# Attention scores of both heads of a pair on half the array's rows each, in three passes, with score tiles in a ring of five PSUM banks

## The chip, the cores and the metric

The kernel runs on all 8 cores of one Trainium2 chip. Each core does two of the sixteen sequences, with no traffic between cores. The metric is the device time of one launch in microseconds (us), that of the slowest core.

## The reference

All inputs are float32. `x` is 16 x 512 x 128.

```python
x = x + 0.5 * ffn(layernorm(x))          # mixture of 8 experts, top 2
x = x + attn(layernorm(x))
x = x + 0.5 * ffn(layernorm(x))

def attn(x):                             # 16 heads of 64
    qkv = einsum('bsm,qhdm->bqhsd', x, W_qkv)
    # the first 32 of 64 dims of Q and K are rotated:
    # qk * cos + rotate_half(qk) * sin
    scores = einsum('bhqd,bhkd->bhqk', Q, K)
    scores = where(causal, -inf, scores) / sqrt(64)
    out = einsum('bhqk,bhkd->bhqd', softmax(scores), V)
    return einsum('bsh,dh->bsd', out, W_o)

def ffn(x):
    probs = softmax(x @ Wr); topk_p, topk_i = top_k(probs, 2)
    # sum over the two chosen experts e of p_e * (x @ Wi[e]) @ Wo[e]
```

## The kernel before

A core holds everything in SBUF. A sequence has 512 tokens in four tiles of 128 (`QT`). After a prologue (first expert layer of the first sequence, splitting of weights), a loop runs over the two sequences `b` and in each over eight head pairs `p`; an epilogue finishes the last sequence. The programs of the engines are written out by hand, one loop per engine with the same `b`, `p`, and every engine takes its instructions in order, waiting on semaphores. What belongs to no pair (values `V`, expert products `Y1` and `Y2`, output projections `O`, transposes and logits of the layernorms `T` and `L`) is hung into the slots mid, post, end and late of a pair by the table `EXTRAS`; the vector work of layernorms and routing sits at places a to f by the table `VECTOR`. These extras, the projections `Q` and `K` and the spread denominators `R` share two PSUM banks in turn, in the order of `whole_order`.

Precision near float32 at the fast matmul rate comes from splitting: a float32 tile is written as a high part in the rounded format fp32r and a low part, the difference, also fp32r; a product is hi·hi + hi·lo + lo·hi.

For one pair, from projection to output:

- `project` (PE, three matmuls of 512 columns per name) for pair p+2. The bank holds 128 rows, 64 per head.
- `rotate` (DVE): two multiplications from the bank by sine and cosine tables for each of Q and K, into `rot`; then `swap_halves` (DVE), a shuffle within `rot`; then `sum_rotated` (POOL), an addition.
- `high_k`, `high_q` (ACT) round to fp32r: K once over 128 rows, Q once for each head over its 64 rows. `low_k`, `low_q` (POOL) subtract, in the same three pieces.
- `place` (SP): six DMAs per pair put copies at the other 64 rows, so that `K_both` of a head has its high part on one half of the rows and its low part on the other, and `Q_hi` the same high part on both. `Q_lo` has zeros on the rows of the other head.
- `scores` (PE), for one head at a time on all 128 rows: two matmuls for each tile of queries i, of (i+1)·128 columns: Q_hi against K_both is hi·hi + hi·lo, Q_lo against K_both is lo·hi. The tiles of a head are in three units [3], [2, 0], [1], in three fixed banks.
- `maxima` (DVE) adds the causal mask, finds the row minimum of the negated scores and writes `probs`; `exps` (ACT) exponentiates in place and sums; `turn_probs` (PE) makes ten 128x128 transposes of a head, once all its exponentials are done, into pieces of three banks; `copy_pt` (ACT) copies them to `probsT`.
- `weigh_values` (PE), float32: both heads of the pair side by side, each on 64 columns of the array. `spread_den` (PE), `copy_r` (ACT), `normalise` (DVE) divide.

The two heads of a pair follow each other: scores of head h+1 are issued ahead of the transposes of head h, on PE and in the same sense on ACT and DVE. The first pair of the first sequence has no split parts: its scores are plain float32 matmuls on 64 rows (L512), one head after the other.

## Time and profile before

| what | us |
|---|---|
| median of 3 runs | 277.23 |
| lowest and highest of them | 273.13, 284.08 |
| the profiled execution | 274.89 |
| its span on the slowest core (core 2) | 271.6 |
| spans of the eight cores | 267.8 to 271.6 |
| PE busy in the span | 240.7 (89%) |
| DVE busy | 204.8 (75%) |
| ACT busy | 184.8 (68%) |
| POOL busy | 152.1 (56%) |

The profile is of one execution. Its span runs from the first to the last instruction of the slowest core; the 3.3 us between span and time lie around it and are the same for any version. Busy time of PE includes modelled ends of matmuls that overlap their successors, so intervals between starts are the better measure of what an instruction costs there. PE has two lines, its matmuls (PE) and its loads of weights (PEld), one load for each matmul.

### The profile page before, as it was taken

What the parts mean: (1) busy time and instruction counts of PE and PEld (TensorE: products, weight loads), DVE (VectorE), ACT (ScalarE), POOL (GpSimd) and SP (SyncE); (2) the same over time, 40 slices, a digit from 0 to 9 for tenths busy, and PEclk for the clock granted to TensorE, in tenths of its full rate; (3) what the DMA queues carried; (4) which work ended last, traced back from release to release, by engine and by line L of the source; (5) the groups of instructions that cost most, each with busy time, mean ns of one, the idle gap of its engine ahead of it and who ended that gap; (6) DMA issues with size and microseconds to landing.
All of it is one profiled execution on the core that took longest, in us unless ns stands there. A gap on an engine that the chain in (4) does not pass through costs nothing.

```text
span 271.6 us, 4703 instructions; the slowest of 8 cores (267.8 to 271.6 us)
## 1 busy us (share of the span) xinstructions
PE 240.7 (89%) x1405; PEld 185.2 (68%) x1405; DVE 204.8 (75%) x681; ACT 184.8 (68%) x503; POOL 152.1 (56%) x143
## 2 busy tenths in 40 slices
PE   6995859989997999987999999697999969999980
PEld 4784525666875696955878697576879747877860
DVE  2597463789899696999877589878888993661696
ACT  1256117458967676787898887789897959872733
POOL 5035896534375849986656547344653744504474
PEclk9999775699998999999999999889999988999996
DMA  5990001303150403231413404031514313100011
GB/s 119 308 291 3 0 2 40 77 0 82 39 116 3 95 21 70 51 87 31 116 43 76 100 18 116 4 92 26 117 23 97 77 43 80 36 4 0 0 32 45
DMA packets 11528, 17.51 MB, mean 64 GB/s; under 512 B 2032, under 2 KB 4336, under 8 KB 11376
## 3 DMA queue, kind: packets, MB, share of 16 engines
q1 hardware_dynamic: 10944, 17.02, 25.3%
q10 hardware_dynamic: 560, 0.20, 0.3%
q8 instruction: 11, 0.18, 0.3%
q14 instruction: 13, 0.11, 0.1%
HBM read 4.89 MB, written 0.52 MB: 20 GB/s over the span
## 4 chain that ended last, share of the span: by engine, by line
PE 48%; DVE 13%; ACT 8%; issue 3%; DVEq 0%
PE banks L556 10%; PE banks L534 10%; PE banks L587 5%; PE banks L517 5%; ACT probs L767 5%; PE banks L515 4%; ACT probsT L779 3%; PE banks L567 3%; PE banks L476 2%; PE banks L395 2%; PE banks L480 2%; PE banks L477 2%; DVE X L1062 2%; DVE probs L1139 1%; PE banks L388 1%
## 5 line engine op out<-in xcount | busy, mean ns | idle before, releaser
L1139 DVE CUSTOM_DVE_ANT_0 probs<-banks,causal 128x512 f32<-128x512 f32 (+3 forms) x128 | 57.2, 488 | 31.4 <-PE banks L517 24.8
L767 ACT ACTIVATE probs<-probs,negmax 128x512 f32<-128x512 f32 (+3 forms) x128 | 70.6, 557 | 14.2 <-DVE negmax L1139 14.0
L779 ACT ACTIVATE probsT<-banks 128x512 f32<-128x512 f32 (+1 forms) x96 | 47.0, 522 | 26.4 <-PE banks L534 25.8
L1313 POOL TENSOR_TENSOR rot<-rot 128x512 f32<-128x512 f32 x30 | 38.6, 1286 | 40.1 <-DVE rot L1098 38.9
L534 PE MATMUL banks<-ident,probs 128*128 128x128 f32 x320 | 45.3, 293 | 4.3 <-ACT probs L767 4.3
L515 PE MATMUL banks<-K_both,Q_hi 128*128 128x512 f32 (+1 forms) x120 | 42.1, 351 | 2.6 <-DVE negmax L1139 2.3
L534 PEld LDWEIGHTS banks<-ident,probs 128*128 128x128 f32 x320 | 37.9, 150 | 5.4 <-ACT probs L767 5.0
L556 PE MATMUL banks<-probsT,V 128*64 128x512 f32 (+3 forms) x256 | 38.1, 440 | 0.0
L517 PE MATMUL banks<-K_both,Q_lo 128*128 128x512 f32 (+1 forms) x120 | 36.3, 327 | 0.0
L556 PEld LDWEIGHTS banks<-probsT,V 128*64 128x64 f32 x256 | 17.0, 137 | 22.6 <-issue 19.9
L1325 POOL TENSOR_TENSOR K_lo<-rot,K_hi 128x512 fp32r<-128x512 f32 x15 | 19.3, 1284 | 23.4 <-issue 21.5
L515 PEld LDWEIGHTS banks<-K_both,Q_hi 128*128 128x128 f32 x120 | 23.0, 192 | 6.7 <-issue 3.0
L767 ACT ACTIVATION_READ_ACCUMULATOR probs<-probs,negmax 128x1 f32 x128 | 24.7, 193 | 0.0
L517 PEld LDWEIGHTS banks<-K_both,Q_lo 128*128 128x128 f32 x120 | 23.3, 194 | 1.6
L395 PE MATMUL banks<-Q_lo 128*128 128x512 f32 x69 | 20.9, 456 | 2.8 <-POOL Q_lo L1412 2.6
L1335 POOL TENSOR_TENSOR Q_lo<-rot,Q_hi 64x512 fp32r<-64x512 f32 x15 | 19.1, 1275 | 7.3 <-ACT Q_hi L811 6.9
L1098 DVE STREAM_SHUFFLE rot<-rot 128x512 f32<-128x512 f32 x30 | 20.9, 739 | 0.0
L1341 POOL TENSOR_TENSOR Q_lo<-rot,Q_hi 64x512 fp32r<-64x512 f32 x15 | 19.4, 1295 | 2.2
L1088 DVE TENSOR_TENSOR rot<-banks,tables 128x512 f32<-128x512 f32 x28 | 19.1, 681 | 0.3 <-PE banks L480 0.3
L395 PEld LDWEIGHTS banks<-Q_lo 128*128 128x128 f32 x69 | 14.7, 221 | 6.4 <-POOL Q_lo L1412 2.6
L1089 DVE TENSOR_TENSOR rot<-banks,tables 128x512 f32<-128x512 f32 x28 | 19.0, 679 | 0.0
L811 ACT ACTIVATE Q_hi<-rot 64x512 fp32r<-64x512 f32 x30 | 18.7, 624 | 0.4
(116 smaller groups left out, 458.0 us busy)
## 6 DMA issues: line engine op xcount, KB each, us to landing
K_both<-K_hi SPq DMA_DIRECT2D x30, 128.0 KB, 2.3
K_both<-K_lo SPq DMA_DIRECT2D x30, 128.0 KB, 2.3
Q_hi<-Q_hi SPq DMA_DIRECT2D x30, 128.0 KB, 2.3
wn<-in_L_attn_W_qkv_dram SPq DMA_DIRECT2D x1, 1024.0 KB, 8.7
probsT<-in_L_ffn_Wi_dram SPq DMA_DIRECT2D x2, 256.0 KB, 4.4
probsT<-in_L_ffn_Wo_dram SPq DMA_DIRECT2D x2, 256.0 KB, 6.9
wn<-in_L_attn_W_qkv_dram SPq DMA_DIRECT2D x1, 512.0 KB, 11.2
WoT<-in_L_attn_W_o_dram SPq DMA_DIRECT2D x1, 512.0 KB, 11.5
```

The lines of the kernel that those rows point to most:

```text
L395: pe.matmul(o, Q_lo[:, 0, 0, 0:P], Q_lo[:, 0, 1, :], start=True, stop=True)
L515: pe.matmul(flat[:, at:at + n], Q_hi[:, r, a, q], K_both[:, r, a, 0:n], start=first_of_unit, stop=False, skip_group_check=True)
L517: mm = pe.matmul(flat[:, at:at + n], Q_lo[:, r, a, q], K_both[:, r, a, 0:n], start=False, stop=(i == SCORE_UNITS[u][-1]), skip_group_check ...
L534: mm = pe.transpose(flat[:, col:col + P], probs[:, h % 2, at:at + P], ident[:, :])
L556: mm = pe.matmul(banks[a * DK:(a + 1) * DK, O_BANK, j * P:S], V[:, j, hd * DK:(hd + 1) * DK], probsT[:, a, at:at + S - j * P], start=(n == ...
L767: ex = act.activation(probs[:, h % 2, cols], probs[:, h % 2, cols], ACT.Exp, scale=-1.0, bias=negmax[:, h % 2, i:i + 1], accum_out=den[:, ...
L779: act.activation(probsT[:, h % 2, at:at + n], flat[:, PROBT_COL[u]:PROBT_COL[u] + n], ACT.Copy).then_inc(pt_copied, 1)
L1098: dve.stream_shuffle(rot[:, r, n + 1, :], rot[:, r, n + 1, :], mask=swap).then_inc(turned_half, 1)
L1139: mx = dve.tensor_tensor_reduce(probs[:, h % 2, cols], flat[:, cols], causal[:, S - (i + 1) * P:S], -1.0, 3e38, ALU.add, ALU.min, negmax[: ...
L1313: pool.tensor_tensor(rot[:, r, n, :], rot[:, r, n, :], rot[:, r, n + 1, :], ALU.add).then_inc(qk_sum, 1)
L1325: pool.tensor_tensor(K_lo[:, :], rot[:, r, 2, :], K_hi[:, :].bitcast(F32), ALU.subtract).then_inc(low_done, 1)
L1341: pool.tensor_tensor(Q_lo[OWN[1], r, 1, :], rot[OWN[1], r, 0, :], Q_hi[OWN[1], r, 1, :].bitcast(F32), ALU.subtract).then_inc(qk_done, 1)
```

## The change

**Scores.** `place`, `K_both` and all its DMAs go. `qk_hi` and `qk_lo` hold Q and K side by side, 64 rows for each head. For each tile of queries there are three passes (hi·hi, hi·lo, lo·hi) and in each pass one matmul for head 0 on rows 0 to 63 and one for head 1 on rows 64 to 127, into two different banks. So 24 matmuls on 64 rows stand where 16 on 128 rows stood. The first pair has one float32 matmul per tile and head, in the same alternation.

**Banks.** A unit of one head takes one bank of a ring of five, `UNIT_BANKS`, six units in a pair (`unit_no`). The transposes of a unit go back into the bank its scores were in, so a bank is free when `copy_pt` has copied them. `scores` waits for the copy of the unit that was in that bank five units earlier. `turn_probs` and `copy_pt` work by unit, and unit [2, 0] is copied by two ACT instructions for each head instead of one.

**Parts.** `high_qk` rounds Q and K of a pair in one ACT instruction of 1024 columns, `low_qk` subtracts in one POOL instruction of 1024 columns. `rotate` is one multiplication and one shuffle, both from the bank; the multiplication by the sine moves to POOL (`sum_rotated`). `rot` has three buffers instead of two. `A1` of the table `VECTOR` moves from place c to e. The bodies of all engines are written anew for this order: units 0, 1, 2 of both heads, with unit 2 transposed in the next pair.

```diff
-                    def scores(b, h, units, start=False):
...
-                                pe.matmul(flat[:, at:at + n], Q_hi[:, r, a, q], K_both[:, r, a, 0:n],
-                                          start=first_of_unit, stop=False, skip_group_check=True)
-                                mm = pe.matmul(flat[:, at:at + n], Q_lo[:, r, a, q], K_both[:, r, a, 0:n],
-                                               start=False, stop=(i == SCORE_UNITS[u][-1]), skip_group_check=True)
+                    def scores(b, p, u):
...
+                        taken_before = unit_no(pair, u, 1) - len(UNIT_BANKS)
+                        if taken_before >= 0:
+
+                            pe.wait_ge(pt_copied, taken_before + 1)
+                        for i in UNITS[u]:
+                            at, n, q = SCORE_AT[i], (i + 1) * P, slice(i * P, (i + 1) * P)
+                            hi, lo = qk_hi[:, pair % 2], qk_lo[:, pair % 2]
+                            passes = [(hi, hi), (hi, lo), (lo, hi)] if pair else [None]
+                            for n_, parts in enumerate(passes):
+                                for a in range(2):
+                                    if pair:
+                                        left, right = parts[0][OWN[a], 0, q], parts[1][OWN[a], 1, 0:n]
...
+                    def high_qk(b, sh, p):
...
+                        act.activation(qk_hi[:, k % 2, :, :], rot[:, r, 0:3:2, :], ACT.Copy).then_inc(parts_high, 1)
...
-                        dve.tensor_tensor(rot[:, r, n + 1, :], o, tables[:, n + 1, :], ALU.mult).then_inc(rotated, 1)
-                        dve.tensor_tensor(rot[:, r, n, :], o, tables[:, n, :], ALU.mult).then_inc(shared_read_dve, 1)
...
+                        dve.tensor_tensor(rot[:, r, n, :], o, tables[:, n, :], ALU.mult)
+                        dve.stream_shuffle(rot[:, r, n + 1, :], o, mask=swap).then_inc(shared_read_dve, 1)
...
+                        pool.tensor_tensor(rot[:, r, n + 1, :], rot[:, r, n + 1, :], tables[:, n + 1, :], ALU.mult
+                                           ).then_inc(sin_done, 1)
...
+                        pool.wait_ge(parts_high, k)
+                        pool.tensor_tensor(qk_lo[:, k % 2, :, :], rot[:, r, 0:3:2, :], qk_hi[:, k % 2, :, :].bitcast(F32),
+                                           ALU.subtract).then_inc(parts_low, 1)
```

The order of PE's work in a pair is now, as its body has it:

```diff
+                            scores(b, p, 0)
                             if started:
-                                turn_probs(b, 0 if h else -1, (h - 1) % H)
-                            scores(b, h, (2,), not started)
+                                turn_probs(b, sh, pp, 2)
+                                if more:
+                                    project(b, nsh, pn, ("Q",))
                             run(extras(p, "mid", first, last), b)
+                            scores(b, p, 1)
                             if started:
-
                                 if more:
-                                    project(b, nsh, pn)
+                                    project(b, nsh, pn, ("K",))
                                 weigh_values(b, sh, pp, first and p == 1)
+                            turn_probs(b, 0, p, 0)
+                            if started:
                                 spread_den(b, sh, pp)
+                            scores(b, p, 2)
                             run(extras(p, "post", first, last), b)
-
-                            scores(b, h + 1, (0, 1))
-                            turn_probs(b, 0, h, not started)
-                            scores(b, h + 1, (2,))
+                            turn_probs(b, 0, p, 1, (0,))
                             run(extras(p, "end", first, last), b)
+                            turn_probs(b, 0, p, 1, (1,))
```

On PE in a pair in the middle of the first sequence, before: the scores of one head (L515, L517), the ten transposes of the head before it (L534), its last tile, then an expert product.

```order
L515 MATMUL banks<-K_both,Q_hi 128x512
L517 MATMUL banks<-K_both,Q_lo 128x512
L515 MATMUL banks<-K_both,Q_hi 128x384
L517 MATMUL banks<-K_both,Q_lo 128x384
L515 MATMUL banks<-K_both,Q_hi 128x128
L517 MATMUL banks<-K_both,Q_lo 128x128
L534 MATMUL banks<-ident,probs 128x128 x10
L515 MATMUL banks<-K_both,Q_hi 128x256
L517 MATMUL banks<-K_both,Q_lo 128x256
L388 MATMUL banks<-M_hi,xT_hi 128x512
```

The same place now, from the values' product (L532) on: eight transposes (L515 is now the transpose), the denominators, the last unit of both heads in three passes (L501, x2 is one matmul for each head), and then the transposes of unit [2, 0].

```order
L532 MATMUL banks<-probsT,V 64x512 x2
L532 MATMUL banks<-probsT,V 64x384 x2
L532 MATMUL banks<-probsT,V 64x256 x2
L532 MATMUL banks<-probsT,V 64x128 x2
L515 MATMUL banks<-ident,probs 128x128 x8
L543 MATMUL banks<-ident,inv_wide 128x128 x4
L501 MATMUL banks<-qk_hi 128x256 x2
L501 MATMUL banks<-qk_lo,qk_hi 128x256 x2
L501 MATMUL banks<-qk_hi,qk_lo 128x256 x2
L515 MATMUL banks<-ident,probs 128x128 x8
```

The scores have moved from two places per pair of 8 matmuls each to three places of 6, 12 and 6, and the transposes from ten at a time to 4, 8 and 8 (or 4 and 4 around an extra).

On ACT in a pair without extras, before: exponentials (L767), the rounding of K (L803) and of Q (L811), the copies of transposes (L779).

```order
L779 ACTIVATE probsT<-banks 128x512 x2
L767 ACTIVATE probs,den<-probs,negmax 128x512
L803 ACTIVATE K_hi<-rot 128x512
L767 ACTIVATE probs,den<-probs,negmax 128x384
L767 ACTIVATE probs,den<-probs,negmax 128x128
L767 ACTIVATE probs,den<-probs,negmax 128x256
L811 ACTIVATE Q_hi<-rot 64x512 x2
L788 ACTIVATE R<-banks 128x512
L779 ACTIVATE probsT<-banks 128x256
```

Now (L767 is the wide rounding, L743 the exponentials, L755 the copies):

```order
L755 ACTIVATE probsT<-banks 128x2x128 x2
L767 ACTIVATE qk_hi<-rot 128x1024
L743 ACTIVATE probs,den<-probs,negmax 128x512 x2
L743 ACTIVATE probs,den<-probs,negmax 128x384
L743 ACTIVATE probs,den<-probs,negmax 128x128
L743 ACTIVATE probs,den<-probs,negmax 128x384
L743 ACTIVATE probs,den<-probs,negmax 128x128
L755 ACTIVATE probsT<-banks 128x4x128 x2
L775 ACTIVATE R<-banks 128x512
L743 ACTIVATE probs,den<-probs,negmax 128x256 x2
L755 ACTIVATE probsT<-banks 128x3x128
L755 ACTIVATE probsT<-banks 128x128
```

The copies of unit [2, 0] now stand behind the exponentials of the last unit, and the rounding stands ahead of all exponentials of the pair.

## Rows read from the trace of the kernel before

**Rows 1.** The page, part 1: busy time of each engine, its share and its instructions.

```profile
PE 240.7 (89%) x1405; PEld 185.2 (68%) x1405; DVE 204.8 (75%) x681; ACT 184.8 (68%) x503; POOL 152.1 (56%) x143
```

**Rows 2.** Stretches, core 2: width, busy PE PEld DVE ACT POOL, PE clock, DMA share, GB/s.

```profile
38.00:50.00 12.00, 11.84 (x24) 6.65 (x25) 5.28 (x26) 5.15 (x14) 7.45 (x7) 0.50 0.26 61
90.00:119.00 29.00, 28.91 (x196) 22.60 (x196) 23.99 (x72) 21.10 (x59) 23.50 (x25) 1.00 0.28 64
119.00:125.00 6.00, 3.48 (x24) 2.81 (x23) 5.92 (x26) 4.29 (x13) 4.11 (x4) 1.00 0.38 87
170.00:182.00 12.00, 9.71 (x53) 7.27 (x53) 9.83 (x32) 10.06 (x27) 4.69 (x4) 0.86 0.13 29
```

**Rows 3.** Timeline of PE, the scores of one head: start, length, instruction, count.

```profile
131.47 0.48 PE L515 MATMUL banks<-K_both,Q_hi 128*128 128x512 f32 x1
131.78 0.39 PE L517 MATMUL banks<-K_both,Q_lo 128*128 128x512 f32 x1
132.01 0.34 PE L515 MATMUL banks<-K_both,Q_hi 128*128 128x384 f32 x1
132.19 0.35 PE L517 MATMUL banks<-K_both,Q_lo 128*128 128x384 f32 x1
...
132.55 1.28 PE L534 MATMUL banks<-ident,probs 128*128 128x128 f32 x10
133.58 0.36 PE L515 MATMUL banks<-K_both,Q_hi 128*128 128x256 f32 x1
...
133.91 1.95 PE L587 MATMUL banks<-WoT,OT 128*128 128x128 f32 x16
```

**Rows 4.** Timeline of PE and PEld around the values' product.

```profile
128.43 0.40 PE L480 MATMUL banks<-xT_lo,W_hi 128*128 128x512 f32 x1
128.75 0.14 PEld L556 LDWEIGHTS banks<-probsT,V 128*64 128x64 f32 x2 [0.36 <-issue]
128.75 2.37 PE L556 MATMUL banks<-probsT,V 128*64 128x512 f32 x16
131.06 0.66 PE L567 MATMUL banks<-ident,inv_wide 128*128 128x128 f32 x4
132.51 1.08 PEld L534 LDWEIGHTS banks<-ident,probs 128*128 128x128 f32 x10
```

**Rows 5.** Waits of PE, longest in total: us, times, longest.

```profile
PE banks L408 <- DVE xn L956: 5.5, 3, 3.0
PE banks L534 <- ACT probs L767: 4.3, 5, 1.2
```

**Rows 6.** Timeline of PE in the first pair.

```profile
38.16 4.60 PE L512 MATMUL banks<-OT 64*128 64x512 f32 x8 [3.05 <-DVE OT L1125]
42.70 0.79 PE L388 MATMUL banks<-W_hi,xT_hi 128*128 128x512 f32 x1
45.55 3.78 PE L512 MATMUL banks<-OT 64*128 64x512 f32 x6
```

**Rows 7.** Groups by shape: count, busy us, mean ns, idle before.

```profile
L779 ACT ACTIVATE probsT<-banks 128x512 f32<-128x512 f32 x64 | 34.9, 591 | 2.7 <-PE banks L534 2.2
L811 ACT ACTIVATE Q_hi<-rot 64x512 fp32r<-64x512 f32 x30 | 18.7, 624 | 0.4
L767 ACT ACTIVATE probs<-probs,negmax 128x256 f32<-128x256 f32 x32 | 16.0, 499 | 0.0
L779 ACT ACTIVATE probsT<-banks 128x256 f32<-128x256 f32 x32 | 12.3, 385 | 23.7 <-PE banks L534 23.7
L1088 DVE TENSOR_TENSOR rot<-banks,tables 128x512 f32<-128x512 f32 x28 | 19.1, 681 | 0.3 <-PE banks L480 0.3
L1313 POOL TENSOR_TENSOR rot<-rot 128x512 f32<-128x512 f32 x30 | 38.6, 1286 | 40.1 <-DVE rot L1098 38.9
```

**Rows 8.** The page, part 6: one of three kinds of `place`'s DMAs, us to landing.

```profile
K_both<-K_hi SPq DMA_DIRECT2D x30, 128.0 KB, 2.3
```

More of the change, by code:

```diff
@@ L158, in reader_of @@
 def reader_of(unit):
-    kind, b, p = unit
-    if kind in ("Q", "K") and (b, p) == (0, 1):
-        return "act"
-    return READER.get(kind, "dve")
+    return READER.get(unit[0], "dve")
 class Banks:
@@ L521, in turn_probs @@
[L521 to L535 removed]
+                        elif u == 0:
+                            pe.wait_ge(parts_low, pair)
@@ L1458, in body @@
-                            for slot in ("post", "end", "late"):
-                                run(extras(p, slot, first, last), b, last and p == NPAIR - 1 and slot == "late")
+                            sh1, p1 = after(p, 1)
+                            roots(b, p, "a", first, last)
+                            if started and not (last and sh1):
+                                low_qk(b, sh1, p1)
+                            if not started:
+                                sum_rotated(0, 0, 1, 0)
+                                low_qk(0, 0, 1)
+                            elif more:
+                                sum_rotated(b, nsh, pn, 0)
@@ L1460, in body @@
+                            run(extras(p, "late", first, last), b, last and p == NPAIR - 1)
                             roots(b, p, "ef", first, last)
```

386 lines of the change are left out of this document (148 added, 238 removed).

## The prediction

> **What bounds the kernel now.** I read the busy shares first, then stretches of the trace, then the timeline of one pair. PE leads with 240.7 us of 271.6 [rows 1], but a busy share is an average, so the stretches decide. From 90 to 119 us, more than two pairs, PE is busy for 28.91 of 29.00 us at the full clock [rows 2]: there the time is the sum of PE's work, and whatever other engines save is worth nothing. From 119 to 125 PE works for 3.48 us of 6.00 and DVE for 5.92 [rows 2]: a layernorm's chain on DVE and POOL sets the time. The same happens about once per layernorm and routing stage; the waits of PE for `xn` are 5.5 us in total and those of the transposes for exponentials 4.3 us [rows 5]. Around 170 to 182 the clock's mean is 0.86 after such a wait [rows 2]. So most pairs are bound by PE's work, a few by DVE's chain. The first pair is a case of its own: PE is full from 38 to 50 us at clock 0.50, which is the lower level of 1.2 GHz [rows 2, 6], after 3.05 us of idleness.
>
> **PE's work on scores, the main term.** The sum is made against the profiled execution, 274.89 us, which lies 2.3 us below the median shown. Before, one head costs from 131.47 to 132.55 and from 133.58 to 133.91, together 1.41 us [rows 3]; a pair 2.82 us. A matmul of 512 columns takes 0.23 from start to start (131.78 to 132.01), one of 384 takes 0.18 [rows 3]. A small matmul can't be shorter than its weight load; ten transposes with ten loads of 128 columns take 1.03 us from 132.55 to 133.58 [rows 3, 4], so about 0.10 to 0.11 each.
>
> Now a pair has twelve passes: three each of 512, 384, 256 and 128 columns, with two matmuls in each, one for each head. If the two run side by side the streaming is 3 x (0.23 + 0.18 + 0.11 + 0.11) = 1.89 us. No row shows two halves of the rows in use at once. The nearest is the product with the values, where the two heads have half of the columns each [rows 4]: 16 matmuls in 2.31 us (128.75 to 131.06), two for each of 512, 384, 256 and 128 columns per head. A float32 matmul is recorded twice and takes two cycles per column each time: in the first pair 1280 x 2 x 2 / 1.2 GHz = 4.27 us of the 4.54 that one head takes [rows 6]. At 2.4 GHz that makes 2.13 us for one head and 4.27 for two in turn. So they run side by side, and both first weight loads start together (two in 0.14 us). I take the same for rows.
>
> The switch between the whole array and halves of it has a price. Around the values' product it can be read: the matmul ahead starts at 128.43 and would be followed at 128.66, the product starts at 128.75, that is 0.09 lost, and its 2.31 us are 0.18 more than 2.13 [rows 4]. So 0.27 us for each excursion. For scores the first load has 128 columns instead of 64, some 0.04 more: 0.31. There are three excursions per pair (units 0, 1, 2), 0.93 us. The sum is 1.89 + 0.93 = 2.82 us: exactly what it was. Besides, the transposes now stand in smaller groups between fp32r matmuls, and the first fp32r matmul behind a transpose or a float32 one is 0.08 late (0.31 instead of 0.23 at 131.47 [rows 3]); there are about two more such places per pair. Over 15 pairs I get 15 x 0.16 = **+2.4 us**. The bounds: excursions for 0.09 only (just the entry) give 2.16 + 0.16 per pair, -7.5 us; two weight loads in turn in each pass give 12 x 0.22 = 2.64 instead of 1.89, +11.3 us on top of +2.4.
>
> A rule of the Trainium skill speaks against the change here. After TensorEngine Tiling (Array Packing), Key Properties, changing the tiling mode (not just the tile) drains the engine. The idle 0.36 us of PEld ahead of the values' loads agrees [rows 4]. The same page, Theoretical Speedup, states up to 2x for a contraction of at most 64; by that alone a pair would save 2.82 - 1.89 = 0.93 us, 14 us in all, and the three drains are what stands against it.
>
> **The other engines' work.** DVE: two multiplications of 0.60 from start to start (681 ns long [rows 7]) leave per pair, some 1.2 us. ACT: three roundings of 0.62 [rows 7] become one of 1024 columns, about 1.0, so 0.6 to 0.8 less; the copies become eight instead of six, about +0.2. POOL: it loses three subtractions and gains one of double width and two multiplications, 1286 ns for each 512 columns [rows 7]: from 5 x 1.29 = 6.4 to 6 x 1.29 = 7.7 us per pair. It was busy for 23.50 of 29 us in the densest stretch [rows 2] and would have some 26.6 there. The six DMAs (2.3 us to land [rows 8]) go; they ran beside two pairs of lead and no wait of PE of any size is for them, so **0 us**. In the PE-bound pairs the relief is hidden entirely. In the DVE-bound ones it shortens the way to the next maxima. Of the 9.8 us of [rows 5] I expect 2 us back, **-2.0 us** (bounds 0 and -5): most is a layernorm whose chain (statistics, POOL's power, `xn`, transpose) has the same length, and on POOL it now also stands behind the wide subtraction of 2.6 us.
>
> **The new wait.** Unit 0 of the next pair needs the bank of unit [2, 0] of head 0, which is free after its copy. On ACT this copy stands behind the exponentials of the last unit, and those behind the maxima. The chain from the start of unit 2's scores: scores 0.65, maxima 0.5 with its start, two exponentials 2 x 0.5 [rows 7], copies of 384 and 128 columns 0.65, about 0.1 for signals at each of three steps: 3.1 us. PE has in this time the scores of 0.65 and eight transposes of 0.82, so 1.6 us must be filled by extras in post, end and late. Only in pair 2 of the second sequence (none) and pair 5 (one product of 0.7) are there too few: 1.6 + 0.9 = **+2.5 us**. Queued behind the waiting matmul are the rest of the pair's PE work and with it all.
>
> **The first pair.** Its scores take 4.54 us for one head (38.16 to 42.70) at the half clock and about as much for the other [rows 6]; side by side one head's worth, 4 us, is saved on PE. But what ends this stage is the next layernorm's chain: now the Q of pair 1 is rotated by DVE behind the first maxima, its bank holds up the second value product by a microsecond, and POOL takes the power for the layernorm only after the wide subtraction, which waits for the wide rounding, which waits for exponentials of unit 1. Step by step that comes to within 1 us of the time before. I take **-0.5 us** (bounds +1 and -4).
>
> **The end.** Ten transposes with 1.03 us [rows 3] ahead of the last values' product become four: **-0.6 us**.
>
> **Sum**: 274.9 + 2.4 - 2.0 + 2.5 - 0.5 - 0.6 = 276.7 us. I round my forecast to 276.5, within 1% of the execution profiled and of the median.
>
> **The rivals.**
>
> *Rows are cheaper than columns* (faster). The excursions cost only what the entry costs: -7.5 instead of +2.4, and extras fill the ring's waits: 276.7 - 9.9 = 266.8, with -2 to -3 if DVE's relief counts more: 265. For it: the drain falls in part in time that a weight load would take anyway. Against: the one kind of excursion that the trace has costs 0.27 [rows 4]. Chance 0.26.
>
> *ACT's order and POOL's load decide* (slower). The copies that free banks stand behind six exponentials and a rounding which itself waits for POOL. With my chain of 3.1 us one extra more or less in a pair decides. If ACT is late by 1 us in 10 of 15 pairs, because unit 1's exponentials (2 us, ahead of the copy that unit 2 of the scores waits for) end after PE's value product, the time is 276.7 + 10 = 286.7. It decides once ACT's work from a pair's first copy to the exponentials of unit 1 (0.7 + 1.0 + 1.4 + 2.0 with the maxima's lead of 0.7) exceeds PE's up to unit 2 (about 7.6 us); it is 5.8 in a plain pair, longer where a layernorm stands between. Chance 0.17.
>
> *Weights set the pace* (slower). Two loads of a pass go one behind the other: +11.3 us, 288. Against it stand the two loads that start together [rows 4]. Chance 0.08.
>
> *Weights don't load under a running half* (slower). Each of twelve passes then shows its load of 0.11: 1.3 us per pair, +20 us, 296. The row against it: in the values' product 16 matmuls need no more than 0.18 us beyond their streaming, so loads ran beneath matmuls of the same columns [rows 4]. By TensorE: Matmul & The Clock Gate, Part 3, LDWEIGHTS overlaps with matmuls in flight only when the row group differs, which would give this case; the trace disagrees for columns. Chance 0.04.
>
> **How the numbers follow.** My own case (270.5 to 282) has 0.45. The range must leave out no more than 0.2: down to 265 takes in most of the first rival, up to 289 the second and third. A measurement of this kernel tells about 2% from no change (the three runs spread more). Faster by over 2% is the first rival and a little of my case: 0.28. Slower by over 2%: the three others and a rest of mine, 0.30. Within 2%: 0.42.
>
> **What would show it.** In the timeline after, two L501 matmuls of a pass start within a few ns of each other and passes of 512 columns follow at 0.22 to 0.23; if at 0.43, they don't share the array. Unit 0 with its excursion should take 1.0 us, unit 1 1.2, unit 2 0.65. PE's wait of L501 for ACT's copies L755 should stand at 2 to 4 us in total, not 10. DVE's busy time should fall by some 18 us, ACT's by 6 to 10, POOL's rise by 19. I am wrong if excursions cost under 0.2 or over 0.4 us, or if ACT's copies appear among PE's longest waits in most pairs.

## The result: slower by 4.8%

The kernel after takes 286.5 us, median of 4 runs (285.9 to 301.69, the highest in an execution in which one die ran at a lower clock, which the ratio leaves out); the kernel before, on the same chip, 275.4 us, median of 4 runs (the table of before has three of them). The ratio is 1.0477, with a 95% interval of 1.0448 to 1.0506. The forecast was 276.5 us, next to no change. The time lies inside the range of 265 to 289 and next to the 286.7 of the second rival, but the likeliest case, 270.5 to 282, was wrong.

The profiled execution took 285.9 us, and its slowest core, core 1, spans 284.1 us, against 271.6 before. The page, part 1 (it answers to [rows 1]):

```profile
PE 243.2 (86%) x1525; PEld 174.8 (62%) x1525; DVE 194.2 (68%) x625; ACT 172.3 (61%) x503; POOL 160.6 (57%) x139
```

PE's busy time grew by only 2.5 us, DVE and ACT became freer by 10.6 and 12.5, POOL busier by 8.5. The span grew by 12.5 us, and no engine is nearer to its limit. So it is PE's time without work that grew, by 10.0 us. The waits of PE, in total us, times, longest (they answer to [rows 5]):

```profile
PE banks L501 <- ACT probsT L755: 20.3, 9, 5.6
PE banks L401 <- DVE xn L912: 4.1, 2, 3.0
PE banks L501 <- DVE rot L1070: 3.4, 1, 3.4
```

The first row is new: the scores wait for ACT's copies out of a bank that the ring of five gives them next. One of its nine, 3.25 us, stands in the first pair. The third row is what became of the 3.05 of before [rows 6]. The other 17.1 us of the first row are in the body, the pairs after the first. Against them stand waits that are gone or shorter: the 4.3 of the transposes, 1.4 of those for `xn` [rows 5], and two kinds of the kernel before that [rows 5] leaves out:

```profile
PE banks L515 <- DVE negmax L1139: 2.3, 4, 1.0
PE banks L408 <- ACT V L755: 2.3, 1, 2.3
```

That leaves 6.8 us more of waiting in the body. What the body lost beyond this is work that takes longer: the scores in every pair, and everything that PE does at the lower clock level behind a wait. Both are read below.

Where they stand is seen when the pairs are timed from the start of one values' product to the next, read from the timelines of both kernels. Before, the fifteen intervals are 11.9, 14.8, 13.9, 12.2, 12.7, 10.8, 11.8, 12.9, 14.9, 10.8, 10.8, 11.7, 13.0, 10.5 and 11.3 us; after, 11.7, 17.0, 14.1, 12.7, 15.8, 11.2, 11.7, 13.4, 18.5, 10.9, 11.2, 12.1, 14.4, 10.9 and 10.5. The second, fifth, ninth and thirteenth grew by 2.2, 3.1, 3.6 and 1.4, together 10.3 of the 11.9 us. These are the four pairs in which VectorE (DVE) has work of place "b": gates, or a layernorm's statistics or `xn`. The other eleven grew by 1.6 in all. The remaining 0.6 us of the span lie ahead of the first values' product. The cores differ in single intervals by a microsecond or more; by the medians of the eight cores the four grew by 3.5, 2.2, 4.1 and 2.0, so the place of the loss does not hang on the core shown.

**One such pair, engine by engine.** The timeline of PE in the kernel after (start, length, instruction, count, idle time before it):

```profile
78.82 0.60 PE L543 MATMUL banks<-ident,inv_wide 128*128 128x128 f32 x4
83.03 0.58 PE L501 MATMUL banks<-qk_hi 64*128 64x256 f32 x2 [3.62 <-ACT probsT L755]
...
83.97 1.97 PE L515 MATMUL banks<-ident,probs 128*128 128x128 f32 x8
85.59 0.78 PE L381 MATMUL banks<-M_hi,xT_hi 128*128 128x512 f32 x1
```

The timeline of ACT in the same stretch:

```profile
80.43 0.61 ACT L743 ACTIVATE probs<-probs,negmax 128x384 f32<-128x384 f32 x1 [4.43 <-DVE negmax L1083]
...
82.41 1.05 ACT L755 ACTIVATE probsT<-banks 128x512 f32<-128x512 f32 x2
```

And that of DVE:

```profile
76.02 0.19 DVE L962 TENSOR_REDUCE total<-expo 128x4 f32<-128x32 f32 x1
...
77.08 1.23 DVE L971 TENSOR_TENSOR taken<-rank,rank_table 128x32 f32<-128x32 f32 x1
...
78.63 1.07 DVE L983 TENSOR_TENSOR gate<-chosen,inv_total 128x32 f32<-128x32 f32 x1
79.63 0.54 DVE L1083 CUSTOM_DVE_ANT_0 probs<-banks,causal 128x384 f32<-128x384 f32 x1
```

Read from the bottom: DVE works on the gates from 76.02 to 79.63 and only then on unit 1's maxima. ACT idles 4.43 us for these. The copy of unit 0's bank (82.41), whose input had been ready since the transposes ahead of 78.82, stands behind unit 1's four exponentials on ACT. Unit 2 of the scores takes the bank that this copy frees, so PE waits 3.62 us. And then it runs slowly: the eight transposes take 1.62 us from start to start (83.97 to 85.59) with a granted clock of 0.50, the lower level, from 83.0 to 88.4, where a pair without a wait has 0.93 (139.36 to 140.29, next fence) at 1.00. In the ninth interval the wait is 5.64 us. The other two waits are of 1.93 and 3.89 us; behind each of the four the mean granted clock is below 0.8 for some microseconds.

**The scores themselves** do what was forecast. PE in a pair that waits for nothing, kernel after (it answers to [rows 3]):

```profile
138.28 0.60 PE L543 MATMUL banks<-ident,inv_wide 128*128 128x128 f32 x4
138.81 0.39 PE L501 MATMUL banks<-qk_hi 64*128 64x256 f32 x2
...
139.36 1.09 PE L515 MATMUL banks<-ident,probs 128*128 128x128 f32 x8
140.29 1.95 PE L563 MATMUL banks<-WoT,OT 128*128 128x128 f32 x16
142.17 0.50 PE L501 MATMUL banks<-qk_hi 64*128 64x512 f32 x2
142.51 0.40 PE L501 MATMUL banks<-qk_lo,qk_hi 64*128 64x512 f32 x2
142.74 0.41 PE L501 MATMUL banks<-qk_hi,qk_lo 64*128 64x512 f32 x2
143.07 0.66 PE L515 MATMUL banks<-ident,probs 128*128 128x128 f32 x4
...
144.36 0.44 PE L501 MATMUL banks<-qk_hi 64*128 64x384 f32 x2
...
145.36 0.50 PE L469 MATMUL banks<-xT_hi,W_hi 128*128 128x512 f32 x1
145.70 0.40 PE L470 MATMUL banks<-xT_hi,W_lo 128*128 128x512 f32 x1
```

Two matmuls of 512 columns, one for each head, pass in 0.23 us (142.51 to 142.74): they run side by side. Unit 2 takes 0.55 us, unit 0 0.90, unit 1 1.00, together 2.45. Each entry is paid on the neighbours besides: the 16 products of `WoT` take 1.88 us (140.29 to 142.17) instead of 1.70 (133.91 to 135.61 before), the four spread sums 0.53 instead of 0.41 [rows 3, 4], and the fp32r matmul behind unit 1 takes 0.34.

### The profile page after: what moved, and what is told of

Read it like the earlier page. It is cut to its first block, busy times and chain, and to the rows that moved or that the text cites. A ratio compares the mean times of both kernels' runs of the same rounds, so it can differ in the third digit from the quotient of the medians.

```text
span 284.1 us, 4715 instructions; the slowest of 8 cores (282.1 to 284.1 us)
## 1 busy us (share of the span) xinstructions
PE 243.2 (86%) x1525; PEld 174.8 (62%) x1525; DVE 194.2 (68%) x625; ACT 172.3 (61%) x503; POOL 160.6 (57%) x139
## 4 chain that ended last, share of the span: by engine, by line
PE 64%; DVE 14%; ACT 11%; issue 5%; POOL 5%; DVEq 0%; POOLq 0%; ACTq 0%
PE banks L501 13%; PE banks L515 12%; PE banks L532 9%; ACT probs L743 6%; PE banks L563 5%; PE banks L388 4%; PE banks L381 4%; PE banks L382 3%; PE banks L383 3%; DVE probs L1083 3%; PE banks L469 2%; ACT probsT L755 2%; POOL W_lo L1325 2%; DVE xn L912 2%; PE banks L470 2%
## 5 line engine op out<-in xcount | busy, mean ns | idle before, releaser
L743 ACT ACTIVATE probs<-probs,negmax 128x512 f32<-128x512 f32 (+3 forms) x128 | 70.4, 553 | 37.6 <-DVE negmax L1083 37.6
L755 ACT ACTIVATE probsT<-banks 128x512 f32<-128x512 f32 (+3 forms) x128 | 47.3, 430 | 30.4 <-PE banks L515 30.2
L1261 POOL TENSOR_TENSOR qk_lo<-rot,qk_hi 128x1024 fp32r<-128x1024 f32 x15 | 35.7, 2383 | 46.7 <-ACT qk_hi L767 46.5
L515 PE MATMUL banks<-ident,probs 128*128 128x128 f32 x320 | 50.6, 298 | 0.0
L1248 POOL TENSOR_TENSOR rot<-rot,tables 128x512 f32<-128x512 f32 x30 | 38.4, 1281 | 18.4 <-DVE rot L1043 17.5
L515 PEld LDWEIGHTS banks<-ident,probs 128*128 128x128 f32 x320 | 38.2, 151 | 12.8 <-issue 10.1
L501 PE MATMUL banks<-qk_hi 64*128 64x512 f32 (+3 forms) x120 | 24.1, 396 | 17.2 <-ACT probsT L755 17.1
L532 PE MATMUL banks<-probsT,V 128*64 128x512 f32 (+3 forms) x256 | 38.0, 439 | 0.1
L532 PEld LDWEIGHTS banks<-probsT,V 128*64 128x64 f32 x256 | 17.0, 136 | 22.4 <-issue 19.6
L501 PEld LDWEIGHTS banks<-qk_hi 64*128 64x128 f32 x120 | 11.6, 189 | 29.7 <-ACT probsT L755 23.0
L743 ACT ACTIVATION_READ_ACCUMULATOR probs<-probs,negmax 128x1 f32 x128 | 24.2, 189 | 0.0
L1042 DVE TENSOR_TENSOR rot<-banks,tables 128x512 f32<-128x512 f32 x30 | 20.6, 688 | 2.8 <-PE banks L473 2.8
L1043 DVE STREAM_SHUFFLE rot<-banks 128x512 f32<-128x512 f32 x30 | 22.2, 740 | 0.0
L388 PE MATMUL banks<-zeros 128*128 128x512 f32 x69 | 20.0, 440 | 1.3 <-POOL zeros L1330 1.3
L1274 POOL TENSOR_TENSOR Z<-Z 128x512 f32<-128x512 f32 x8 | 10.5, 1318 | 18.8 <-DVE Z L999 17.2
L501 PE MATMUL banks<-qk_hi,qk_lo 64*128 64x512 f32 (+3 forms) x120 | 20.2, 330 | 0.0
L501 PE MATMUL banks<-qk_lo,qk_hi 64*128 64x512 f32 (+3 forms) x120 | 20.1, 329 | 0.0
L469 PE MATMUL banks<-xT_hi,W_hi 128*128 128x512 f32 x32 | 15.9, 498 | 1.7 <-issue 1.5
```

What stands on the lines that cost most here:

```text
L388: pe.matmul(o, zeros[:, 0:P], zeros[:, :], start=True, stop=True)
L469: pe.matmul(o, W_hi[:, w, cols], xT_hi[""][:, :], start=True, stop=False)
L501: mm = pe.matmul(unit_bank(pair, u, a)[:, at:at + n], left, right, start=(i == UNITS[u][0] and n_ == 0), stop=ends, skip_group_check=True)
L515: mm = pe.transpose(unit_bank(pair, u, a)[:, to:to + P], probs[:, a, at:at + P], ident[:, :])
L532: mm = pe.matmul(banks[a * DK:(a + 1) * DK, O_BANK, j * P:S], V[:, j, hd * DK:(hd + 1) * DK], probsT[:, a, j, j * P:S], start=(j == 0), st ...
L743: ex = act.activation(probs[:, a, cols], probs[:, a, cols], ACT.Exp, scale=-1.0, bias=negmax[:, a, i:i + 1], accum_out=den[:, p % 2, i, a: ...
```

## The experiments

All are edits of the kernel after, but for two of the kernel before, and ratios are against the kernel before on the same chip. The theory by then: **vector work of place "b" ahead of unit 1's maxima holds ACT's queue, and through it the bank that unit 2 needs; POOL's longer instructions stretch that work, and the clock falls behind each wait.** The rivals: PE's halves cost more than seen; ACT's order alone is at fault; the wide subtraction on POOL is too late.

**1. Place "b" behind unit 1's maxima.**

```diff
-                            own(b, p, "b", first, last)
                             maxima(b, p, 1)
                             if started and more:
                                 rotate(b, nsh, pn, 2)
+                            own(b, p, "b", first, last)
```

> The changed kernel with the vector work of place b (layernorm and gates) moved behind the maxima of unit 1 and the rotation of K on DVE, and its counterpart on POOL likewise. Theory of the queue (the four long waits of unit 2's scores, 3.62, 1.93, 5.64 and 3.89 us, come from maxima of unit 1 that stand behind this work, the exponentials behind the maxima and the bank's copy behind the exponentials): 275 to 281 us, PE's wait of L501 for L755 falls from 20.3 us to under 9, the mean clock rises from 0.92 to at least 0.935. Rival (the row passes and their switches cost the time on PE): 285 to 287, as before the move. Second rival (DVE and POOL simply have too much work in these pairs, in whatever order): the wait moves to unit 0 or to xn and the time stays within 2 us of 286.

Measured: 282.74 us, 1.036 [1.0334, 1.0386]. The direction is right, the size below the expected, and the clock of the profiled core rose to 0.924, not 0.935. Waits of PE:

```profile
PE banks L501 <- ACT probsT L755: 10.2, 6, 3.2
PE banks L401 <- DVE xn L912: 6.8, 2, 3.9
```

Half of the new wait is gone, and of unit 2's four long waits none over 0.4 us is left. But in two of these pairs a wait for unit 0's bank came in their place (2.20 us in the first of them, at 85.22), the waits for `xn` grew from 4.1 us, and one of 4.0 for a copy of `V` by ACT came up. So the second rival of the expectation is right on where the wait goes, though the time fell by more than its 2 us. Experiment 6 shows why late work alone helps little.

**2. The copy of unit 0 ahead of unit 1's exponentials on ACT.**

```diff
+                            copy_pt(b, 0, p, 0)
                             exps(b, p, 1)
                             if not started:
                                 high_qk(b, nsh, pn)
-                            copy_pt(b, 0, p, 0)
```

> The changed kernel with ACT's copies of unit 0's transposes moved ahead of the exponentials of unit 1, so that the bank for unit 2 no longer depends on unit 1's maxima. Theory of the queue: the waits of L501 unit 2 for L755 vanish (under 4 us left), but in plain pairs unit 1's exponentials now start only when PE has transposed unit 0, some 2 us later, and PE waits for them at its transposes L515: about 1 us in each of 10 pairs. In sum 278 to 286. Rival (PE's own work): no wait worth naming changes and the time stays at 286.

Measured: 295.26 us, 1.081 [1.0792, 1.0829], a miss. Waits of PE:

```profile
PE banks L515 <- ACT probs L743: 16.9, 21, 3.6
```

The wait for the bank fell to 2.6 us as meant, and a dearer one took its place, 21 times: the exponentials now stand behind a copy that itself waits for PE's transposes. Thirteen of the fifteen intervals grew against the kernel before. ACT's order is better as the change has it; what stands ahead of it on DVE is the fault.

**3. All passes of one head, then all of the other,** in each tile (the loops over heads and passes exchanged).

> The changed kernel with all passes of head 0 ahead of those of head 1 in each tile of queries, so that no two matmuls in a row use different halves of the rows (the first pair too). If two halves run side by side, a pair's scores cost 1.6 to 1.9 us more than now: 15 x 1.7 less what falls into waits of PE, plus 4 us in the first pair at the half clock: 300 to 315 us. If they do not share the array anyway (rival for the whole loss), it stays at 286.

Measured: 286.9 us, 1.0502 [1.0483, 1.0522], no change, a miss. PE's timeline:

```profile
141.32 0.50 PE L501 MATMUL banks<-qk_hi 64*128 64x512 f32 x2
141.66 0.40 PE L501 MATMUL banks<-qk_lo,qk_hi 64*128 64x512 f32 x2
...
142.22 0.66 PE L515 MATMUL banks<-ident,probs 128*128 128x128 f32 x4
```

The six matmuls still take 0.90 us in three steps, and the two of `qk_hi` start within 0.01 us of each other (one row, x2), though two other matmuls stand between them in the program. So the edit did not make what it meant, halves in turn, and it prices nothing; it shows that the order inside a tile doesn't matter. The expectation read an unchanged time as a sign that the halves don't share the array; the steps of 0.23 us for two matmuls of 512 columns (141.66 to 141.89 here, too) speak against that. The rule of the Trainium skill (TensorE: Matmul & The Clock Gate, Part 3, The mechanism) that matmuls start and end strictly in program order is not what this trace records.

**4. The wide subtraction on POOL as two of 512 columns.**

```diff
-                        pool.tensor_tensor(qk_lo[:, k % 2, :, :], rot[:, r, 0:3:2, :], ..., ALU.subtract)
+                        for n in range(2):
+                            pool.tensor_tensor(qk_lo[:, k % 2, n, :], rot[:, r, 2 * n, :], ..., ALU.subtract)
```

> The changed kernel with POOL's wide subtraction of 1024 columns as two of 512. Theory that a POOL instruction in progress holds up small DVE instructions (xn took 2.49 us beside the wide subtraction, 0.34 at its least): the first xn beside it falls from 2.49 to about 1.3 us, the total of PE's waits falls by 1 to 2 us, the time is 284 to 286. If the length of a single POOL instruction doesn't matter: 286 to 287, xn as long as before.

Measured: 287.42 us, 1.0537 [1.0513, 1.0561], a miss, slightly slower if anything. The wait for ACT's copies is 20.9 us, the intervals are those of the change to 0.3 us. The first step of the expectation came true: the longest `xn` fell from 2.49 to 1.42 us. But with one more POOL instruction in the stretch all four `xn` are now stretched instead of three, and together they take 5.19 us instead of 5.31. So how POOL's work is cut up is not the cause; its sum may be, and experiment 5 asks for that.

**5. The multiplication with the sine back on DVE,** as before the change: two multiplications from the bank and a shuffle in place, POOL only sums.

> The changed kernel with the multiplication by the sine back on DVE (two multiplications and a shuffle in place, as in the kernel before) and the sum alone left on POOL: 2.56 us per pair less on POOL, 1.2 us more on DVE. Theory that POOL's instructions hold up DVE's (each of four xn took until a POOL instruction ended, 5.31 us for 1.4 us of work): xn in pair 1 of the second sequence falls to 3 to 4 us, the wait of unit 2 there from 5.64 to 4 us, and the total is 281 to 285. Rival (DVE's own busy time is what counts, so the move to POOL was right): DVE has 18 us more to do and the time is 287 to 291.

Measured: 284.31 us, 1.0383 [1.0288, 1.0478], inside the expected range, but the interval reaches up to the ratio of the change, so the gain by itself is not clear of noise. The parts moved as expected: the four `xn` of the ninth interval take 3.66 us instead of 5.31, and the wait there is 4.56 instead of 5.64. POOL is busy for 122.2 us instead of 160.6, DVE for 205.0 instead of 194.2; the wait for the copies is 18.5.

**6. Both: place "b" late and the sine on DVE.**

> The last kernel with place b moved behind the maxima of unit 1 as well, which alone gave 4 us. If the two causes are separate (order on DVE, and POOL's hold on xn), the gains add: 277 to 281. If moving b already removed what POOL's relief could give: 282 to 284.

Measured: 272.28 us, 0.9971 [0.9943, 0.9999], far below the expected. Alone, the two edits were worth 1.2 and 0.9 points of the ratio, the second within its noise; together 5.1. The wait for the copies is 9.8 us, and the four intervals are 12.1, 11.6, 14.0 and 12.3. Why they help each other is seen in the gates' rows. DVE in the kernel of experiment 1:

```profile
79.09 1.20 DVE L965 TENSOR_TENSOR rank<-row,col 128x32 f32<-128x32 f32 x1
...
80.32 1.31 DVE L971 TENSOR_TENSOR taken<-rank,rank_table 128x32 f32<-128x32 f32 x1
...
81.97 1.10 DVE L983 TENSOR_TENSOR gate<-chosen,inv_total 128x32 f32<-128x32 f32 x1
```

POOL in the same stretch of the same kernel:

```profile
78.95 1.28 POOL L1252 TENSOR_TENSOR rot<-rot 128x512 f32<-128x512 f32 x1
80.32 1.27 POOL L1248 TENSOR_TENSOR rot<-rot,tables 128x512 f32<-128x512 f32 x1
81.67 1.35 POOL L1252 TENSOR_TENSOR rot<-rot 128x512 f32<-128x512 f32 x1
```

Each stretched DVE instruction ends within 0.06 us of the end of POOL's (start and length added up): 80.29 and 80.23, 81.63 and 81.59, 83.07 and 83.02. The gates take 4.0 us, and with place "b" late it is unit 2's maxima that come late: ACT idles 2.67 us for them. DVE in the kernel of experiment 6:

```profile
78.96 0.17 DVE L965 TENSOR_TENSOR rank<-row,col 128x32 f32<-128x32 f32 x1
...
79.17 1.30 DVE L971 TENSOR_TENSOR taken<-rank,rank_table 128x32 f32<-128x32 f32 x1
...
80.80 0.19 DVE L983 TENSOR_TENSOR gate<-chosen,inv_total 128x32 f32<-128x32 f32 x1
```

Beside one POOL instruction instead of three, the gates take 2.1 us, and that fits. One edit moves the work to a place with room for some 2 us, the other makes it that short.

**7. Gates at place "c", statistics left at "b" ahead of unit 1's maxima, POOL's power first in its queue** (sine on DVE as well). The edit also moves the `xn` that follows the statistics from place "e" to "c", ahead of unit 2's maxima.

> Sine on DVE, and the layernorm and gates placed by what waits for them: the power of place b ahead of the wide subtraction on POOL, statistics of the next sequence ahead of unit 1's maxima on DVE (1.6 us), gates and xn behind the rotation of K, ahead of unit 2's maxima. Theory: in pair 5 of the first sequence the power stood 4 us behind POOL's subtraction and sums, so the interval to the next values' product falls from 15.8 to 13 us; in all 274 to 279. If POOL's queue is not what delays the layernorm: as the kernel with place b moved and the sine on DVE, within 1 us.

Measured: 276.75 us, 1.0115 [1.0031, 1.0199]: in the expected range, yet 1.4 points above experiment 6. The pair with the statistics is back at 15.8 us, though the power now comes ahead of POOL's subtraction. PE waits three times there: 1.11 us for unit 2's bank, behind the statistics; 1.01 for `xn`; and 1.77 for unit 0's bank, behind 2.61 us in which ACT idles for unit 2's maxima, since the four `xn`, 3.3 us long beside POOL, stand ahead of these. So an early power alone does not shorten that pair, and what stands on DVE ahead of both units' maxima sets its length; the run does not tell the price of the early statistics from that of the early `xn`, since it moved both.

**8. The waits kept, the clock held:** 12, 6, 20 and 14 matmuls of zeros ahead of the spread sums of the four pairs.

```diff
                         o = claim("R", b, sh, p)
+                        keep_warm(o, WARM_WAIT.get(pair_no(b, sh, p) + 1, 0))
```

> The changed kernel with matmuls on zeros put into PE's four longest waits for unit 2's bank (12, 6, 20 and 14 of 512 columns, into the denominators' bank, whose content they don't change since the transposes follow). The waits stay. Theory that a part of the loss is the clock, which fell to 1.2 GHz after each of these waits (eight transposes took 1.97 us instead of 1.09): mean clock 0.93 to 0.95 instead of 0.92, time 280 to 284. If the clock costs nothing there, because PE only waits less later: 286 to 288.

Measured: 282.59 us, 1.0321 [1.0225, 1.0417], as expected. The mean granted clock of the eight cores, from 0.92 to 0.934 before the edit, is now from 0.955 to 0.963, more than expected. PE's timeline in the first of these pairs:

```profile
78.94 3.00 PE L389 MATMUL banks<-zeros 128*128 128x512 f32 x12
...
83.52 0.38 PE L502 MATMUL banks<-qk_hi 64*128 64x256 f32 x2 [1.14 <-ACT probsT L757]
...
84.07 1.09 PE L516 MATMUL banks<-ident,probs 128*128 128x128 f32 x8
84.92 0.48 PE L382 MATMUL banks<-M_hi,xT_hi 128*128 128x512 f32 x1
```

Unit 2 starts no earlier (83.52), but the eight transposes take 0.85 us, not 1.62. The four intervals are 14.8, 15.2, 17.5 and 13.5 us, together 4.7 shorter. So about 4 of the 11 us lost are this aftermath of the waits.

**9. Zeros in experiment 6's short waits,** one pair too early.

> The kernel with late place b and the sine on VectorE, and in the two pairs of the second sequence where unit 2 of the scores still waits 0.74 and 0.29 us and unit 0 right behind it 1.25 and 1.81 us (values' product to values' product 13.1 and 12.1 us), three and two matmuls of zeros of 0.22 us ahead of the spread sums. They only cover waits. Theory (the half clock that follows such waits costs about as much as the waits): the rows of 183 to 187 us fall back to the full clock, worth 1.3 us there and up to 1 us at 220 us: 270.0 to 271.5 where the kernel without them has 272.3. Rival (the wait of unit 0 alone is enough to lower the clock): no change, within 0.5 us of it.

Measured: 272.89 us, 0.9967 [0.9937, 0.9996]: no change against experiment 6, outside the expected range. The pairs had been counted wrongly: the zeros ran one pair early, and the run doesn't test what it was meant to.

**10. The kernel before with all of place "b" late.**

> The kernel before with one edit: place b's vector work after the second head's first maxima instead of ahead of them. It asks whether the lateness of place b is a gain for itself or only mends what the change did. In the kernel before the two pairs with place b in the first sequence take 14.8 and 12.2 and the two of the second 14.9 and 10.8 us. Theory (the change made place b costly, since the exponentials of unit 1 and the copy behind them now hold up unit 2 of the scores; before, only one head's scores hung on it): little to gain, 0 to 2 us, 0.99 to 1.00 of the kernel before. Rival (place b held the kernel before up as well, so late b would carry both kernels): 3 to 5 us faster, 0.98 to 0.99.

Measured: 272.22 us, 0.996 [0.9945, 0.9976]: a gain, of the size that the theory allowed. But the intervals of the profiled core say more. (The expectation names two wrong pairs: the four with place "b" took 14.8, 12.7, 14.9 and 13.0 us.) The second, ninth and thirteenth went to 12.1, 12.8 and 10.8; the fifth, with the statistics, grew to 15.4, as `xn` came too late: PE waits 3.00 us for it at 124.03. The fifteen together are 3.1 us shorter. And once the DMAs are in the way: PE waits 1.16 us for a copy of `Q_hi` at 186.13.

**11. The zeros of experiment 9 where they belong:** `{10: 3, 13: 1}` in place of `{9: 3, 12: 2}`.

> As the kernel with late place b, the sine on VectorE and zeros ahead of two spread sums, but the zeros stand where the last run's trace shows they were meant to: in that one they came a pair too early (at 165.4 us, where they covered 0.7 of a wait of 0.97, and at 203 us, where nothing waited). Now three in the pair whose unit 2 waits 0.74 and whose unit 0 waits 1.25 us behind it, one in the pair with 0.29 and 1.81 us. Theory (short waits one behind the other cost the clock, so that filling the first saves the second's aftermath): the passes of 183 to 187 us at 0.22 us instead of 0.35, 1.3 us, and up to 1 at 221 us: 0.992 to 0.995 of the kernel before. Rival (the longer second wait is enough): level with the kernel without zeros, 0.997.

Measured: 271.38 us, 0.9924 [0.9899, 0.9949], as expected, though the interval overlaps with that of experiment 9. PE's timeline in experiment 9, zeros in the wrong pair:

```profile
183.71 0.60 PE L502 MATMUL banks<-qk_hi 64*128 64x512 f32 x2 [1.26 <-ACT probsT L757]
184.05 0.69 PE L502 MATMUL banks<-qk_lo,qk_hi 64*128 64x512 f32 x2
184.48 0.69 PE L502 MATMUL banks<-qk_hi,qk_lo 64*128 64x512 f32 x2
```

The same place in experiment 11:

```profile
178.43 0.94 PE L389 MATMUL banks<-zeros 128*128 128x512 f32 x3
...
182.75 0.50 PE L502 MATMUL banks<-qk_hi 64*128 64x512 f32 x2 [1.26 <-ACT probsT L757]
183.05 0.43 PE L502 MATMUL banks<-qk_lo,qk_hi 64*128 64x512 f32 x2
183.28 0.42 PE L502 MATMUL banks<-qk_hi,qk_lo 64*128 64x512 f32 x2
```

The wait of 1.26 us is the same, but behind it passes follow at 0.23 instead of 0.43, and the interval is 11.5 us instead of 13.1. What differs is the wait of 0.74 us about 3 us earlier, which the three matmuls fill. This is the changed kernel's best version, 0.8% faster than the kernel before.

**12. The kernel before with only the gates late,** statistics where they stood.

```diff
-    (1, 'b'): [('A2', -1)],
+    (1, 'c'): [('A2', -1)],
-    (2, 'b'): [('P1', 1)],
+    (2, 'c'): [('P1', 1)],
-    (5, 'b'): [('P2', -1), ('S', 1)],
+    (5, 'b'): [('S', 1)],
+    (5, 'c'): [('P2', -1)],
```

> The kernel before with only the gates and the second normalised gates late (one place on, after the second head's first maxima), the next sequence's statistics and normalisation left where they stood. In the last run, with all of place b late, the two pairs with gates and the third of the second sequence went from 14.8, 14.9 and 13.0 us to 12.1, 12.8 and 10.8, but the pair of the statistics from 12.7 to 15.4: its normalised tiles came 3 us late for TensorE. Theory (late gates are a gain for the kernel before too, and its cost there was the statistics alone): the three gains of 7 us stay and the 2.7 go, but since 3 to 4 us of that sum did not show in the time of the last run (1.2 us), the time falls by 3 to 5: 0.982 to 0.99. Rival (the pairs' gains are given back elsewhere whatever is late): 0.995, as before.

Measured: 269.34 us, 0.9858 [0.9817, 0.9899], as expected, and the fastest of all. On core 1 of its profiled execution the four intervals are 12.1, 12.7, 12.8 and 10.8 us, and so are the medians of its eight cores. (What the expectation calls the second normalised gates is `A2`, the second layernorm's `xn`, and `P2`, the second gates.) So late gates help the old scheme too, and with them it stands 0.7 points below the changed kernel's best; the intervals of the two ratios meet at 0.99.

## Why the prediction was wrong

**The step that failed is "The new wait"**, put at +2.5 us. It took the waits for a bank to be unit 0's, behind a chain of 3.1 us, in pairs without extras. The wait forecast for pair 2 of the second sequence is there, 1.26 us of the 1.6; the 0.9 of pair 5 is not. But the costly ones are unit 2's, 3.62, 1.93, 5.64 and 3.89 us, in the four pairs with place "b". I had followed what is queued on ACT ahead of the copy, and not what is queued on DVE ahead of the maxima that ACT waits for. Before the change that work stood between the two heads' maxima as well, but only one head's scores hung on it; now both do, and a bank besides. Its trace even showed the beginning of this, in a row that [rows 5] leaves out: PE's scores wait four times, 2.3 us in all, for DVE's maxima, at 82.26, 83.46, 219.53 and 220.72, all in two of the pairs with place "b". The longest of them:

```profile
219.53 0.47 PE L515 MATMUL banks<-K_both,Q_hi 128*128 128x512 f32 x1 [1.01 <-DVE negmax L1139]
```

Experiments 1 and 6 show that it is this order, with the length that POOL gives to the work, and experiment 8 that some 4 us of the price are the clock behind the waits. The step had no term for that, although the 0.86 of [rows 2] showed it.

**DVE's relief** was put at -2.0 us, bounds 0 and -5. DVE's busy time fell by 10.6 us, not 18, and in the four pairs with place "b" nothing came back. POOL has a part in this, as it took over the multiplications: small DVE instructions last until POOL's ends (experiment 6's rows, where experiment 1's gates take 4.0 us, not 2.1). The text counted POOL's load as its own affair. But such stretching was there before too: the `xn` have 11.7 us in both kernels, and the small instructions of gates, statistics and denominators grew by some 3 us in sum. And 26 multiplications left DVE, not 30 (59 and 33 in the two traces). Experiments 5 and 6 price POOL's share: 0.9 points of the ratio alone, 3.9 together with the order (1.036 to 0.9971). POOL's busy time rose by 8.5 us, not 19, and ACT's fell by 12.5, not 6 to 10.

**PE's scores**, +0.16 us per pair, measured +0.4 in a pair full of PE's work: 2.45 us for the units instead of 2.82, but 0.18 ahead of unit 0, 0.12 ahead of unit 2, 0.29 around unit 1, and 0.18 more for twenty transposes in three groups instead of two. An excursion to the row halves so costs about 0.38 us (the 2.45 and the 0.59 around them, less the 1.89 of the passes, over three), not 0.31, still within the 0.2 to 0.4 that the prediction allowed. The sum of both was nearly right for the kernel, +1.6 us in the eleven plain intervals where +2.4 was forecast for fifteen. Side by side was right (two of 512 in 0.23 us), so were the hidden DMAs: no wait of PE in the kernel before was for them.

**The first pair** was forecast at -0.5 us. PE's timeline of the kernel after (it answers to [rows 6]):

```profile
35.44 2.08 PE L501 MATMUL banks<-rot 64*128 64x512 f32 x4 [3.44 <-DVE rot L1070]
...
48.30 1.22 PE L501 MATMUL banks<-rot 64*128 64x256 f32 x4 [3.25 <-ACT probsT L755]
```

Two heads' first tiles pass in 2.0 us side by side, but the next stage waits, 3.25 us of it for the same kind of bank as in the body. From the first scores to the first values' product it is 28.4 us (35.44 to 63.87), against 25.1 before (38.16 to 63.23); by the medians of the eight cores 27.2 against 24.8. So the step was off by 3 to 4 us, outside its bound of +1, and that the product comes only 0.6 us later than before is luck: what stands ahead of the first scores became 2.7 us shorter, 1.3 of it in PE's wait for its tile of zeros at the very start (2.63 us before, 1.34 after), and the sum had no term for that. **The end** came out as forecast: the last interval is 0.8 us shorter.

**The rivals.** *ACT's order and POOL's load decide* gave 286.7 us and names the queue in which the wait shows. But it had 1 us in ten of fifteen pairs, from ACT's own length; in fact four pairs lose 10.3 us, from DVE's. Its number is right by accident. A chance of 0.17 for it was too low: the text itself said of a plain pair that it had room, and of a pair with a layernorm that it had less, and did not work that out. *Rows are cheaper*, *Weights set the pace* and *Weights don't load under a running half* are ruled out by the rows of 138 to 145 us. The sum of *Rows are cheaper* also has a slip: its 266.8 still holds the 2.5 us of the ring's waits, which it takes as filled.

## What to carry to other kernels

When a change lets two halves of a pair share one unit, take each queue in the pairs that are not plain, and follow the other work that stands ahead of the step on which now both halves hang; a mean pair doesn't show it. Look through all of PE's waits in the trace of before, the short ones too: one that is small now can show on what the new order will hang. Count for each wait its aftermath at the lower clock, and for work moved to POOL what DVE loses beside it. Before a reordering is put down to the credit of a new scheme, give it to the old one too.

## What the runs showed of the hardware

**A DVE instruction can be held until POOL's ends.** The worst case in the kernel after, DVE's timeline, `xn` of four tiles:

```profile
172.14 5.31 DVE L912 TENSOR_SCALAR xn<-X,meanvar,rstd 128x128 f32<-128x128 f32 x4
```

and POOL's beside it:

```profile
172.18 2.36 POOL L1261 TENSOR_TENSOR qk_lo<-rot,qk_hi 128x1024 fp32r<-128x1024 f32 x1
174.50 1.27 POOL L1248 TENSOR_TENSOR rot<-rot,tables 128x512 f32<-128x512 f32 x1
```

A tile's `xn` takes 0.34 us at the median and 2.49 at the most, here beside the subtraction of 1024 columns; with that cut in two (experiment 4) the most is 1.42. Three of the four here end 0.08 us behind the end of a POOL instruction. The maxima, which read a bank, keep their length beside POOL: 0.54 and 0.55 us at 76.39 and 77.07 in experiment 1's kernel, under a wide subtraction from 75.24 to 77.63, as DVE's timeline has it:

```profile
77.07 0.55 DVE L1083 CUSTOM_DVE_ANT_0 probs<-banks,causal 128x384 f32<-128x384 f32 x1
```

Both agree with the Trainium skill, GPSIMD Engine Reference, 1. Specifications: POOL shares its interfaces to the SBUF with VectorE, and contends with instructions of two SBUF inputs or in a two-port mode. Not expected was the size, in these rows the whole rest of POOL's instruction, so that DVE pays by the length of POOL's instructions and not by its own.

**Halves of the array run together in either order of issue:** six matmuls of a tile of 512 columns take 0.90 us in both (experiment 3).

**Short idle times one behind the other can lower the clock where one alone did not.** In experiment 11 a wait of 1.26 us left the granted clock at 1.00; in experiment 9 the same wait, 0.74 us of idleness closely ahead of it, was followed by 0.50 to 0.60 for some 3 us. It is not certain each time: by the traces of all eight cores the clock stayed at 1.00 behind this wait alone on all 40 cores of five runs (the kernel after and experiments 3, 4, 8 and 11), and with the shorter one ahead of it on 16 of 32 (experiments 5, 6, 7 and 9; in experiment 5 on all eight). What tells these cases apart is open.
